# A gated delta-rule layer with experts: the last u of a chunk turned, copied and multiplied in two halves

## The edit

The last u of a chunk is made in two products of eight heads each (128x256) instead of one of 128x512. Each half has its own turn, copy and semaphore counts: the first half's turn goes through `bank_t`, the second's through `bank_c`, so it waits for the level's last use of that bank. The first two products across chunks wait for the first copy, the other two for the second. TensorE issues both turns before the products. ScalarE's copy of z now stands behind both copies of the turned u instead of ahead of them.

```diff
-        ut_mm = counted("ut_mm", 4)
+        ut_mm = counted("ut_mm", 5)
...
-        ut_cp = counted("ut_cp", 4)
+        ut_cp = counted("ut_cp", 5)
...
-        u_ready = counted("u_ready", 4)
+        u_ready = counted("u_ready", 5)
...
+            def last_turn(m, x):
+
+                pe.wait_ge(u_ready.sem, u_ready.at(m, 4 + x))
+                if x:
+                    pe.wait_ge(c_used.sem, c_used.at(m, 3))
+                else:
+                    pe.wait_ge(ut_cp.sem, ut_cp.at(m, 3))
+                for g in range(2):
+                    mm = pe.transpose((bank_c if x else bank_t)[:, g * P:(g + 1) * P],
+                                      uc[:, (2 * x + g) * P:(2 * x + g + 1) * P], ident)
+                mm.then_inc(ut_mm.sem, 1)
...
-            def z_cross():
+            def z_cross(m=None):
 
                 for g in range(4):
+                    if m is not None and g % 2 == 0:
+                        pe.wait_ge(ut_cp.sem, ut_cp.at(m, 4 + g // 2))
                     mm = pe.matmul(bank_z[g // 2][:, (g % 2) * 256:(g % 2 + 1) * 256], utc[:, g * P:(g + 1) * P],
                                    cross[:, g * 256:(g + 1) * 256], start=False, stop=(g % 2 == 1),
                                    skip_group_check=True)
...
                     small_sum(m, rc if b or c or q is not None else 0, 1)
-                    level_turn(m, 4, uc, 4)
-                    pe.wait_ge(ut_cp.sem, ut_cp.at(m, 4))
-                    z_cross()
+                    last_turn(m, 0)
+                    last_turn(m, 1)
+                    z_cross(m)
                     experts(q, b, c, 3)
...
-                copy((utc if i == 4 else ut)[:, 0:cols], bank_t[:, 0:cols]).then_inc(ut_cp.sem, 1)
+                copy(ut[:, 0:cols], bank_t[:, 0:cols]).then_inc(ut_cp.sem, 1)
+
+            def last_turned(m, x):
+                act.wait_ge(ut_mm.sem, ut_mm.at(m, 4 + x))
+                copy(utc[:, 256 * x:256 * x + 256], (bank_c if x else bank_t)[:, 0:256]).then_inc(ut_cp.sem, 1)
...
             def z_copy(m, c):
 
                 act.wait_ge(wk_ready.sem, wk_ready.at(m, -1))
-                act.wait_ge(u_ready.sem, u_ready.at(m, 4))
+                act.wait_ge(u_ready.sem, u_ready.at(m, 5))
                 copy(z[c][:], bank_k[:]).then_inc(zs_cp.sem, 1)
...
                 turned_fours(m)
+                last_turned(m, 0)
+                last_turned(m, 1)
                 z_copy(m, c)
-                turned(m, 4, 4 * P)
                 experts(q, b, c, 3)
...
                 leaf(3)
-                mul(uc[:], bank_k[:], sufc[c][:]).then_inc(u_ready.sem, 1)
+                for x in range(2):
+                    cols = slice(256 * x, 256 * x + 256)
+                    mul(uc[:, cols], bank_k[:, cols], sufc[c][:, cols]).then_inc(u_ready.sem, 1)
                 level_q(3, 8, 24)
                 fours(zq[last], pre[4][last][:], m)
                 z_init(r, rc, (four + 1) % 4, m)
```

## The program it belongs to

```python
def step(St, inp):
    kt, qt, vt, at, bt = inp
    Sk = jnp.einsum('bhij,bhj->bhi', St, kt)
    err = Sk - vt
    Sn = at[..., None] * St - (bt[..., None] * err)[..., None] * kt[:, :, None, :]
    ot = jnp.einsum('bhij,bhj->bhi', Sn, qt)
    return (Sn, ot)

_, outs = jax.lax.scan(step, S0, (k, q, v, a, beta))      # 2048 steps, 16 heads
o = (layernorm(outs) * ln_g + ln_b) * sigmoid(x @ Wg.T)
# experts, on the same normed x:
h = silu(x @ W_gate[e].T) * (x @ W_up[e].T)               # 256 -> 448
y = sum over the top 4 experts of weight * (h @ W_down[e].T)
return x + o @ Wo.T + y
```

## Where the time went without the edit

| | before |
|---|---|
| time, median of 3 runs | 3474.72 us (3456.87 to 3492.42) |
| profiled execution: time / span | 3451.0 us / 3448.9 us |
| TensorE matmul busy | 2747.9 us (80%) |
| VectorE busy | 2285.6 us (66%) |
| GpSimd busy | 2161.6 us (63%) |
| ScalarE busy | 1596.4 us (46%) |
| granted TensorE clock, mean | 0.896 of full speed |
| L1078 (products across chunks), 520 matmul instructions, median of one | 631 ns |
| VectorE waiting for L1078, 1000 to 3100 us | 105.0 us in 84 waits, the longest 2.6 us |

### Its profile

One profiled execution on the slowest core, in us unless ns is written; L12 is line 12 of the kernel. 1 busy time (PEld: TensorE's weight loads), 2 busy tenths in 40 slices (PEclk: granted clock), 3 DMA queues, 4 the chain that ended last, 5 costly groups with the idle time before them and its releaser, 6 DMA issues. The chain is left out here.

```text
span 3448.9 us, 65667 instructions
## 1 busy us (share of the span) xinstructions
PE 2747.9 (80%) x17728; PEld 2173.1 (63%) x17728; DVE 2285.6 (66%) x7232; ACT 1596.4 (46%) x3734; POOL 2161.6 (63%) x2987
## 2 busy tenths in 40 slices
PE   6999999377667787877887777777877777877799
PEld 3888888355456666655675666665656656655466
DVE  2888888666766676666766676676656656665355
ACT  2666666334433444343434443344434434443565
POOL 1555555578985876766775766677666766675222
PEclk7999999667888889898989898999889989998899
DMA  8535353567686767676776766676676656775653
GB/s 319 181 133 171 127 177 122 183 115 143 122 174 184 174 160 181 161 167 157 168 182 155 178 171 158 160 182 151 184 152 170 180 151 159 178 169 147 239 194 127
DMA packets 545239, 578.28 MB, mean 168 GB/s; under 512 B 253440, under 2 KB 461568, under 8 KB 524288
## 3 DMA queue, kind: packets, MB, share of 16 engines
q1 hardware_dynamic: 472944, 307.07, 38.2%
q0 software_dynamic: 18528, 140.79, 14.4%
q10 hardware_dynamic: 53424, 126.51, 11.2%
HBM read 421.63 MB, written 156.84 MB: 168 GB/s over the span
## 5 line engine op out<-in xcount | busy, mean ns | idle before, releaser
L868 POOL TENSOR_TENSOR leafm<-leafm,decay 128x1792 f32<-128x1792 f32 x65 | 258.7, 3980 | 504.7 <-DMA leafm<-leaf_dram 503.6
L1415 DVE TENSOR_TENSOR bank<-bank,tmp 128x112 f32<-128x112 f32 (+8 forms) x1984 | 482.7, 243 | 73.3 <-DVE tmp L1412 5.2
L414 DVE SCALAR_TENSOR_TENSOR st<-bank,cw,st 128x256 f32<-128x256 f32 x1152 | 463.1, 476 | 95.3 <-ACT st L380 95.3
L1412 DVE TENSOR_TENSOR tmp<-leafm,bank 128x112 f32<-128x112 f32 (+6 forms) x1792 | 398.4, 222 | 151.4 <-POOL leafm L868 51.4
L1053 PE MATMUL bank<-gram,uts 128*128 128x256 f32 x512 | 181.0, 460 | 264.6 <-ACT uts L1221 167.7
L435 POOL TENSOR_TENSOR st<-st,sg 128x768 f32<-128x768 f32 x129 | 233.5, 1810 | 240.2 <-ACT sg L369 231.1
L345 PE MATMUL bank<-xn,w 128*128 x1536 | 359.0, 383 | 20.1 <-DVEq L400 20.1
L998 PEld LDWEIGHTS bank<-xn,wblk 128*112 128x112 f32 x2688 | 333.7, 186 | 23.4 <-issue 14.0
L1287 ACT ACTIVATE state<-state,tot 128x128 f32<-128x128 f32 x1024 | 313.1, 389 | 54.8 <-DVE state L1415 53.8
L998 PE MATMUL bank<-xn,wblk 128*112 128x128 f32 x2688 | 338.0, 281 | 0.0
L345 PEld LDWEIGHTS bank<-xn,w 128*128 128x128 f32 x1536 | 291.9, 190 | 65.5 <-issue 20.2
(11 more groups left out here) (176 smaller groups left out, 5716.5 us busy)
## 6 DMA issues: line engine op xcount, KB each, us to landing
spill<-st SPq DMA_DIRECT2D x136, 640.0 KB, 7.1
inb<-spill ACTq DMA_DIRECT2D x66, 1024.0 KB, 6.3
leafm<-leaf_dram SPq DMA_DIRECT2D x65, 896.0 KB
gram<-g_dram SPq DMA_DIRECT2D x130, 256.0 KB
grams<-gq_dram SPq DMA_DIRECT2D x65, 384.0 KB
nb<-betas ACTq DMA_DIRECT2D x66, 256.0 KB, 6.5
ospill<-ob ACTq DMA_DIRECT2D x66, 256.0 KB, 4.2
kqd<-kqd_dram SPq DMA_DIRECT2D x65, 256.0 KB
```

Source lines behind the costliest of these rows:

```text
L414: ins = dve.scalar_tensor_tensor(out=acc, in0=taps_ps[h % 2][i][:, tap:tap + BLK].rearrange("p (c t) -> p c t", c=CPP), scalar=cw[:, w0:w0 ...
L868: pool.tensor_tensor(leafm[c][:], leafm[c][:], decay[:], ALU.mult).then_inc(leaf_ready.sem, 1)
L1412: return dve.tensor_tensor(o, x, y, ALU.mult)
L1415: return dve.tensor_tensor(o, x, y, ALU.add)
```

## A guess before measuring

It took each chunk's end to be bound by a chain through VectorE, TensorE and ScalarE. A mean 0.3 us gain, 19 us over 64 chunks, was cut to 12 us for the leaf-matrix load, giving 3463 us, range 3425 to 3495.

## On the chip

Change in run time: +0.47%.

The changed kernel takes 3478.69 us (3445.31 to 3523.95, 42 runs) against 3462.16 us (3430.21 to 3511.52, 42 runs) of the kernel before on the same chips: ratio 1.0047, 95% interval 1.0028 to 1.0065. It is slower by half a per cent, about 16 us. The ratio is taken from the fast runs alone, because some executions of either kernel are up to 2.4% slower than its fastest. The profiled execution has a span of 3465.6 us and a mean granted clock of 0.897.

What follows compares the result with a forecast made beforehand.

Steps and rivals of the forecast that it cites:

- the direction: Whole kernel: 12 us faster; chances: faster by over 1% 0.12, within 1% 0.79, slower by over 1% 0.09.
- The turn and copy of the first half overlap the second: Chunk end: first half's turn and copy run while VectorE makes the second half, adding about 0.15 us on VectorE.
- forecast 0.2: Chunk end, in the chunk shown: cross products start at 2001.58 instead of 2001.79 and end 0.2 us earlier.
- Putting the copy of z behind the copy of the turned u: ScalarE at chunk end: z's 0.59 us copy moves behind both half copies; VectorE starts near 2002.7 instead of 2002.95.
- The rival that the prediction named: z copied 1.5 us later delays GpSimd's products, output and ScalarE's loads: 0.5 us a chunk, 3507 us; no separate chance.
- The term that was too small: Chunk end: with a quarter of chunks at low clock, where the 0.59 us copy falls out whole, mean gain 0.3 us.
- The step that failed: Load of leaf matrices sets the pace in some chunks (GpSimd waited 475.1 us), so 19 us gain becomes 12 us.

## Looking back

### Why the prediction was wrong

The forecast was 12 us less, 3463 us counted from a median of three runs of 3474.72 us; it came out about 16 us more (3478.69 against 3462.16 us, ratio 1.0047, 1.0028 to 1.0065). The time lies inside the stated range, 3425 to 3495 us, but only because the range is wide: the direction was wrong.

**The main cause.** The mean length of a chunk is set mostly by the chain of DMAs that spreads the Gram matrices in DRAM and loads them for the next chunk, and much less by the engines' chain that the change shortens. One round of these DMAs takes 36.2 of the 38.9 us of a chunk in the kernel before. With eleven small-element DMAs a chunk left out, the kernel before took 3221.45 us and the changed kernel 3159.71 us: there the change is worth 61.7 us, 1.9%. With all DMAs in place it is worth nothing, and 2.7 us of useless VectorE work added to every chunk of the changed kernel (173 us in all) raised the time by about 16 us only (nothing to 33 us by the ends of the intervals).

**The steps that held.** The turn and copy of the first half overlap the second, and the cross products start 0.18 us earlier in a chunk at full clock (forecast 0.2). Putting the copy of z behind the copy of the turned u costs nothing in the kernel as it is: alone in the kernel before it gave a ratio of 0.999 (0.9954 to 1.0025). The rival that the prediction named, GpSimd and ScalarE held up by the later z, is ruled out at its price: that was 0.5 us a chunk, 32 us, and the interval ends at 0.25%, 8.5 us. What it costs in the engines' chain alone was not measured, since the DMAs hide small costs too; with the DMAs cut the whole change still gained 61.7 us, this part included.

**The term that was too small.** The forecast took a mean gain of 0.3 us a chunk, with a quarter of the chunks at a low clock. In fact 31 of 55 sets of cross products ran long in the kernel before (3.54 us at a granted clock of 0.54 against 1.99 us at 1.00 in the two sets looked at), and 8 of 55 in the changed kernel. The engines' chain became 1.1 us shorter at the last z operation. The lower level, 1.2 of 2.4 GHz, came in the kernel before in 20 of 44 chunks in which the clock was still full at the last u product; in the changed kernel in none of 47. In the kernel before TensorE mostly stands idle for 0.87 and 0.68 us ahead of the products; the split leaves mostly 0.60 and 0.42 us and none between the last turn and the products. The Trainium skill, "TensorE: Matmul & The Clock Gate", section "What's actually happening", has the same two levels, idle at 1.2 and busy at 2.4 GHz, and the granted clocks of 0.54 and 1.00 agree with these levels. That the shorter idle times are what kept the clock up was not tested by itself, and their length alone does not decide it: 20 of the 24 sets at full clock in the kernel before had the same 0.87 and 0.68 us. The count of long sets fell in the same way in the pair with the eleven DMAs left out (20 of 55 to 6 of 55) and in the pair with few gathers (25 of 55 to 6 of 55).

**The step that failed.** The forecast saw GpSimd wait 475.1 us for the load of the leaf matrices and took off a third of the gain for it, 19 us to 12. In fact all of the gain was lost. It should have asked what that chain itself waits for. From 1000 to 3100 us SyncE's queue waited 483.9, 175.8 and 118.7 us for three kinds of its own DMAs, and 114.5 us for an engine's copy of the Gram matrices, in 26 of some 54 chunks. A loop that fills nearly the whole chunk with its own transfers leaves little for the engines to save, though it is not free of them: in those 26 chunks an engine came last. After the change that copy was made 1.0 us earlier from the u product, its first DMA went out at the same distance (12.78 and 12.79 us), and VectorE's wait for the leaf matrices and TensorE's for the Gram matrices rose by 53.5 and 39.3 us, against 84.1 us saved in the wait for the cross products.

**The half per cent.** Why the changed kernel is slower rather than level stays open. In the two traces the queue's three large waits for its own DMAs rose from 778.4 to 838.8 us in the same 2100 us, and its wait for the engine's copy fell from 114.5 to 77.1 us. A part of such a rise is only that the queue comes to its waits earlier. The median landing of the weight gathers rose from 10.7 to 12.0 us, of the input loads from 6.3 to 6.9 us, which fits slower transfers, but each is from one trace, and two runs of nearly the same kernels had gathers of 11.1 us (z copied late, kernel before) and 11.2 us (work added, changed kernel). With most of the gathers' rows left out, the changed kernel was faster than its base, 3245.64 against 3269.06 us. That fits a chain that meets other traffic at a worse moment, but leaving out gathers also takes the DMA chain off the last place, so a collision was not shown by itself. A second candidate was not varied at all: TensorE's mean clock 12 to 20 us after the u product was 0.76 where it had been 0.86. The added VectorE work did not bring the time back, but it was more than the change had saved, so it tells little of an early start as such. The Trainium skill, "DMA: Bandwidth & Descriptors", section "Queues, rings and completion order", says that each DMA engine takes turns packet by packet between the queues that have work. By that rule gathers and loads issued elsewhere slow the chain; that the kernel before gained 2.2% with few gathers is in line with it, and no run here shows the turns themselves.

### What to carry to other kernels

Before pricing a shorter chain of engines, look at the waits of the queue that feeds the next iteration, and at how much of an iteration one round of its DMAs fills: if it waits mostly for its own DMAs, much of what the engines save becomes waiting. A slack test is cheap: add a known delay to the chain that you mean to shorten, and if most of it vanishes from the time, so will most of what you save. Read from the trace how long the added work took, which here was twice what was planned, and which waits it went into. Here the order of work would be the small-element DMAs first (5% by themselves, with their work left out) and the split of the last u after them, where it is worth 1.9%.

### What was not expected of the hardware

TensorE's clock was at the lower level in over half of the cross products (31 of 55 sets) of a kernel whose mean granted clock is 0.896. In 20 of these sets it fell there, 2.0 to 3.1 us after the start of the last u product, though no idle time of TensorE in the 7 us before the fall was longer than 1.07 us; a set took 3.54 instead of 1.99 us. With the idle times mostly at 0.60 and 0.42 us, 47 of 55 sets ran at full clock, but the mean clock of the whole execution stayed at 0.897: in the changed kernel the low stretches lie later in the chunk (12 to 20 us after the u product the mean clock is 0.76, where it was 0.86), while the engines wait for the loads more. With the eleven DMAs left out the mean rises to 0.929 before and 0.938 after.

A VectorE operation of 128x512 elements also had no fixed price. The subtraction that was added, with nothing to wait for, took 0.69 us at its shortest, 1.11 us in the median and 4.34 us at its longest. The long ones go with a busy GpSimd: in the trace, 80 of the 128 ran while GpSimd was busy for over 90% of their length, with a median of 1.64 us, and 13 while it was busy for under 10%, with a median of 0.69 us. GpSimd's work was not varied, so this is what the two engines' rows show side by side, and not a tested cause.
